# Routing weights carried with the rows of a mixture-of-experts layer, scaled on the way out of PSUM, with a new step order

**Profiler page.** How to read it: one execution, slowest core, us unless ns; L and a number is a source line. 1 busy time by engine, 2 the same in 40 slices (tenths; PEclk the granted TensorE clock), 3 DMA queues, 4 the chain that set the end, 5 groups by cost and what they waited for, 6 DMA issues and landing times.

```text
span 291.2 us, 5873 instructions
## 1 busy us (share of the span) xinstructions
PE 262.1 (90%) x1862; PEld 236.9 (81%) x1862; DVE 188.8 (65%) x577; ACT 161.3 (55%) x332; POOL 153.2 (53%) x166
## 2 busy tenths in 40 slices
PE   8699678986998999999999999999999999997850
PEld 8489468875987999889999999988888889996750
DVE  3779886757684646984556487435469635664686
ACT  1697884448966358754296457423746654322710
POOL 3440027787770233357777777777654664626300
PEclk9879797999999999999999999999999999999995
DMA  7989401111115013112231212234555442101293
GB/s 222 475 296 459 204 12 45 58 36 45 57 45 145 20 37 81 50 56 73 75 91 48 74 57 63 74 92 116 157 145 148 140 157 85 48 18 48 64 338 142
DMA packets 21408, 33.47 MB, mean 115 GB/s; under 512 B 3746, under 2 KB 14242, under 8 KB 21154
## 3 DMA queue, kind: packets, MB, share of 16 engines
q1 hardware_dynamic: 16770, 23.61, 24.7%
q0 software_dynamic: 4608, 9.48, 9.9%
HBM read 21.51 MB, written 16.85 MB: 132 GB/s over the span
## 4 chain that ended last, share of the span: by engine, by line
PE 55%; POOL 12%; DVE 12%; issue 7%; ACT 6%; DMA 5%; SPq 1%; DVEq 0%; POOLq 0%; ACTq 0%
POOL rows L440 11%; PE ps L1089 10%; PE ps L899 9%; PE ps L901 8%; PE ps L900 8%; PE ps L1022 6%; PE ps L1075 5%; PE ps L973 3%; PE ps L1051 3%; DVE xs L812 2%; ACT xn L494 2%; PE ps L988 2%; DMA xn<-res 2%; DMA xs<-in_x_dram 1%; DVE hb L830 1%
## 5 line engine op out<-in xcount | busy, mean ns | idle before, releaser
L449 POOL DMA_INDIRECT res<-late x80 | 77.3, 967 | 68.0 <-ACT late L559 50.3
L440 POOL DMA_INDIRECT rows<-xn,idx x64 | 63.8, 998 | 39.7 <-DVE scr L722 20.9
L830 DVE TENSOR_TENSOR hb<-late,ps 128x352 f32<-128x352 f32 x40 | 20.8, 520 | 46.2 <-ACT xgT_hi L546 27.3
L1089 PE MATMUL ps<-wrd,hT 128*128 x320 | 43.2, 278 | 1.9 <-DVE hT L843 1.7
L553 ACT ACTIVATE late<-ps 128x352 f32<-128x352 f32 x40 | 18.5, 464 | 46.8 <-PE ps L901 46.7
L1089 PEld LDWEIGHTS ps<-wrd,hT 128*128 128x128 f32 x320 | 39.8, 191 | 5.0 <-issue 3.9
L1022 PE MATMUL ps<-v,pT 128*128 128x128 f32 x256 | 31.7, 285 | 4.0 <-ACT pT L528 4.0
L1022 PEld LDWEIGHTS ps<-v,pT 128*128 128x128 f32 x256 | 31.1, 201 | 4.8 <-ACT pT L528 4.5
L559 ACT ACTIVATE late<-ps 128x256 f32<-128x256 f32 x40 | 15.4, 385 | 29.8 <-PE ps L1089 26.0
L899 PE MATMUL ps<-wr_hi,xgT_lo 128*128 x80 | 29.4, 367 | 0.0
L843 DVE COPY hT<-ps 128x384 f32<-128x384 f32 x40 | 22.1, 552 | 10.5 <-PE ps L1075 10.1
(11 more groups left out here) (137 smaller groups left out, 561.4 us busy)
## 6 DMA issues: line engine op xcount, KB each, us to landing
rows<-in_blank_dram SPq DMA_DIRECT2D x2, 2580.0 KB, 19.2
late<-rows SPq DMA_DIRECT2D x40, 129.0 KB, 2.3
xn<-res SPq DMA_DIRECT2D x16, 256.0 KB, 3.6
xs<-in_x_dram SPq DMA_DIRECT2D x8, 256.0 KB, 5.5
wrd<-in_w_rd_dram SPq DMA_DIRECT2D x1, 2048.0 KB, 19.3
out_dram<-xs SPq DMA_DIRECT2D x8, 256.0 KB, 3.5
late<-in_w_ru_dram SPq DMA_DIRECT2D x2, 704.0 KB, 10.6
res<-late POOLq DMA_INDIRECT x80, 2.2
```

What stands on the lines that cost most here:

```text
L440: nc.gpsimd.indirect_dma_start(out=rows[g], out_offset=bass.IndirectOffsetOnAxis(ap=idx[:, w, n:n + 1], axis=0), in_=xn[:, b, j], in_offse ...
L449: nc.gpsimd.indirect_dma_start(out=res[g], out_offset=bass.IndirectOffsetOnAxis(ap=xg[:, p % XG_RING, k, D:DX].bitcast(U32), axis=0), in_= ...
L830: nc.vector.tensor_tensor(hb[:, p % 2].rearrange("p (k i) -> p k i", k=2)[:, :, 0:I], gsil[:, p % 2], gur[:, :, I:2 * I], ALU.mult).then_i ...
L1089: ins = nc.tensor.matmul(xy[:, k * D:(k + 1) * D], hT[:, tile(p, k + c)], wrd[:, dn], start=(c == 0), stop=(c == 1), skip_group_check=True)
```

**Old kernel.**

| what | value |
|---|---|
| median of 3 runs | 293.41 us (293.3 to 293.5) |
| profiled execution | 293.04 us, span 291.2 us |
| PE (TensorE) busy | 262.1 us, 90% |
| DVE (VectorE) busy | 188.8 us, 65% |
| ACT (ScalarE) busy | 161.3 us, 55% |
| POOL (GpSimd) busy | 153.2 us, 53% |

**Computes.**

```python
xn = layernorm(x)
# attention, per batch
Q, K, V = xn @ Wq + bq, xn @ Wk + bk, xn @ Wv + bv
att = softmax(Q @ K.T / sqrt(128)) @ V
# routed experts: 8, each token goes to its best 2, intermediate width 176
scores = softmax(xn @ gate_w.T)
w = scores * in_top_2(scores)
h_e = silu(xn @ gate_e.T) * (xn @ up_e.T)
routed = sum_e w_e * (h_e @ down_e.T)
# shared expert, width 352
shared = sigmoid(xn @ sg.T) * ((silu(xn @ gate_s.T) * (xn @ up_s.T)) @ down_s.T)
out = x + att + routed + shared
```

**Change tried.**

- The scattered row gets a second extra word: the token's routing weight for this choice. VectorE writes the weights into `dest` next to the row numbers, and GpSimd copies both words into `xn` ahead of each group of scatters, for the first choice too (that copy stood at the start of the program before). The first scatter of a group now waits for the weights (all 28 routing steps), not for the slots alone (13 steps).
- ScalarE takes a pair's results out of PSUM in two activations, each with the weights as its scale, instead of one copy.
- `add_routed` is two tensor additions of 128x512 per batch, instead of eight scaled additions of 128x128.
- For the last batch, attention is added after the routed results, and each quarter of the batch is stored as soon as it is added.
- `ORDER` is new. Ahead of the first turning of routed rows (B with -1), the old list has all of attention of batches 0 and 1, the scores and three of four transposes of batch 2, the shared expert of batches 0 to 2, two of three gate and up steps of batch 3, and the transposes PX 0 to 6. The new list has attention of batches 0 and 1, the shared expert of batches 0 to 2, and PX 0 to 7. Two inverse deviations (M6 and M7) instead of one now stand between GpSimd's scatters FA1 and FB0 of group 0. The step W2 has moved from ahead of the weights of group 0 to behind them. After the last routed pair (O39) the old list has S, D, T and AV of batch 7 for TensorE; the new one has Q7, AV6, S7, G1 and G2 of batch 7, D, T and AV7.

```diff
--- before.py
+++ after.py
@@ -46,10 +46,12 @@
 WE = 4 * D
 BIG = 16384.0
 
+LATE = (7,)
+
 RING = 8
 XG_RING = 8
 YEV = 4
-DX = D + 1
+DX = D + 2
 HIDR = 4
 AHEAD = 4
 RT = 28
@@ -92,16 +94,17 @@
 
 
 ORDER = """
-    M2 N1 M1 N1 W1 M1 X1 W2 N2 W1 M1 F1 M1 P1 F1 A1 X2 F1 H1 X1 A1 F3 A2 F1 A2 F4 H2 A2 F1 A1 F2 N1 F1
-    A1 F2 H1 N1 F1 A1 F1 W1 A2 F1 A1 F1 P1 H1 A1 H1 X1 A1 H2 A1 H2 A2 M1 H1 F1 W1 A1 X1 A2 N1 H2 F2 A1
-    F1 H1 A1 F1 A1 H1 F1 P1 A1 H1 F1 A1 P1 A2 X1 H1 A1 F1 A1 H1 A2 M1 A1 H1 A5 H1 A1 F2 H1 A1 H1 A3 H1
-    A1 R1 H1 A1 R1 H1 R2 Z4 F1 A1 R1 Z1 R2 A1 Z2 R1 N1 A1 R2 P1 X1 R4 A1 F1 A1 R1 A1 Z1 F1 A1 Z1 R1 F1
-    A2 R1 H1 R2 F1 Z1 H1 A1 R1 H1 A2 F2 R2 H1 F1 R1 F1 R1 A1 R1 H1 P1 A1 H1 R2 H1 R2 A1 Z1 A1 R3 A3 P1
-    R1 A1 Z1 R1 A2 H1 A1 R1 A2 Z1 P1 Z1 R1 A2 R1 A1 Z1 H1 Z1 H1 A1 H1 Z1 R2 A1 R1 A1 H1 A1 Z1 R2 A1 R1
-    H1 Z1 H1 F1 A4 R1 H1 A1 R1 Z1 A1 Z1 A4 Y1 F1 H2 R1 H1 Z2 A1 Y1 A1 R1 A1 R2 H1 A1 R1 A1 R1 Z1 R1 Y1
-    A1 R4 A1 R2 A1 Z1 R3 A1 R6 A1 R3 Z1 A1 R1 H1 Z1 A1 R2 H1 A1 R3 A1 R2 Y1 R1 H1 R1 C1 Z1 R2 H2 A2 R1
-    C1 R1 A1 R1 H1 A1 R2 Z1 R1 Z1 R1 A1 R2 Z1 A1 Z1 R4 A1 R3 H1 R2 Z1 A1 Y1 R3 H1 R2 Z1 R2 H1 Z1 Y1 R1
-    C1 R1 Z1 A1 R1 Z1 A1 R3 A1 R6 Y1 Z1 R2 A4 Y1 A2 C1 A1 H2 A1 H1 A2 Z1 A2 Z1 A1 C2 A1 C2
+    M2 N1 M1 N2 W1 M1 X1 W1 M1 W1 X1 W1 A1 X1 M1 F3 H1 A1 H1 A1 F1 P1 A1 F1 N1 F1 A1 F1 A1 F3 X1 N1 A1
+    P1 F1 H1 A1 F1 A1 F2 A1 F3 H2 A1 F1 A1 H1 F1 A1 F2 M1 A3 N1 X1 H2 F1 H1 A2 H2 M1 A1 X1 H1 A1 H1 A1
+    F3 A2 W1 A3 F1 A1 N1 H1 A1 H1 F1 P1 F1 A1 X1 H1 F1 A1 F1 A1 N1 X1 F1 H2 F1 H1 W1 A1 H1 A1 R1 A1 P1
+    R3 Z1 R1 A1 Z1 R2 Z1 A1 R1 Z1 R1 A1 F2 Z1 H1 R2 H1 R1 Z1 R1 H1 P1 A2 Z1 F1 P1 A2 F1 A1 F1 R2 F1 Z1
+    R1 H1 A1 F1 Z1 R1 F1 R2 Z1 A1 H1 A1 Z1 R1 F1 A1 R1 Z1 F1 R2 Z1 A1 P1 A1 R2 A1 R1 A1 R1 P1 R1 A2 Z1
+    A1 Z2 H1 A1 R1 A2 H1 R1 H1 Z2 A1 Z2 H1 A1 R2 A1 H1 A1 R1 H1 Y1 R2 A2 H1 A1 R2 A1 Z1 A1 R2 A1 R1 Y1
+    R1 H1 R2 A2 R1 A2 R3 A1 H1 Z1 H1 R1 Z1 A2 H1 R2 A1 Z1 A3 H2 R2 A1 R3 A1 H1 Z1 R1 A1 R6 A1 H1 R2 A1
+    R3 A1 R3 A1 H2 A2 R1 A1 R1 A1 Z1 A1 R1 A1 H1 Z1 R1 H1 R2 A1 R4 A2 R3 A1 R2 A1 R2 Z1 R2 C1 H1 Z1 R2
+    A1 R1 A1 R1 Z1 R3 Z1 R1 H1 R2 Z1 C1 R2 A1 Y1 R2 A2 Y1 A1 R1 A1 Z1 Y2 R2 Y1 Z1 H2 A1 Z1 A1 H1 R1 A2
+    R2 H1 R1 A1 R3 C1 A1 R2 A1 R4 A1 R1 A1 R1 A3 H1 A2 Z2 A5 C1 Y1 H1 A1 C1 H1 A1 C1 A3 C1 H1 Z1 H2 Z2
+    C1 A2
 """
 
 
@@ -182,7 +185,8 @@
         steps_k = cst[:, P:P + E * KMAX]
         upto_e = cst[:, P + E * KMAX:CONSTS]
         blkno = sb("blkno", [1, NBLK])
-        dest = sb("dest", [P, K_TOP, GT], I32)
+
+        dest = sb("dest", [P, K_TOP, B * TJ, 2], I32)
         before = sb("before", [P, P], BF16)
         ones = sb("ones", [P, P], BF16)
         mhalf = sb("mhalf", [P, TJ])
@@ -268,7 +272,6 @@
         den = sb("den", [P, GT])
         rden = sb("rden", [P, GT])
         neg, growth, share = sb("neg", [P, B, TJ]), sb("growth", [P, B, TJ]), sb("share", [P, B, TJ])
-        w_a, w_b = sb("w_a", [P, B * TJ]), sb("w_b", [P, B * TJ])
 
         ps = pb("ps", [P, 8, S])
         acc, hh, xy, gur = ps[:, ACC], ps[:, HH], ps[:, XY], ps[:, GUR:GUR + 2]
@@ -399,10 +402,14 @@
                     load_rows(n + XG_RING)
                 if kind == "Y":
                     load_results(n)
-                if kind == "C":
+                if kind == "C" and n not in LATE:
                     sp.wait_ge(s_out, n + 1)
                     sp.dma_start(out_v[n], xs[:, n]).then_inc(s_store, 16)
-            sp.wait_ge(s_store, 16 * B)
+                if kind == "AA" and n in LATE:
+                    for j in range(TJ):
+                        sp.wait_ge(s_ca, TJ * n + j + 1)
+                        sp.dma_start(out_v[n, :, tile(n, j)], xs[:, n, tile(n, j)]).then_inc(s_store, 16)
+            sp.wait_ge(s_store, 16 * (B + (TJ - 1) * len(LATE)))
 
         @block.gpsimd
         def _(pool):
@@ -420,20 +427,20 @@
                 pool.wait_ge(s_suhi, 1)
                 nc.gpsimd.tensor_tensor(su_lo[:], su_raw, su_hi[:].bitcast(F32), ALU.subtract).then_inc(s_sulo, 1)
 
-            def rows_of_results(g, b0, b1, w):
-
-                at = dest[:, w].rearrange("p (b j) -> p b j", j=TJ)[:, b0 - FIRST[g]:b1 - FIRST[g]]
-                nc.gpsimd.tensor_copy(xn[:, b0:b1, :, D].bitcast(I32), at).then_inc(s_dest, 1)
+            def rows_of_results(b0, b1, w):
+
+                at = dest[:, w].rearrange("p (b j) c -> p b j c", j=TJ)[:, b0:b1]
+                nc.gpsimd.tensor_copy(xn[:, b0:b1, :, D:DX].bitcast(I32), at).then_inc(s_dest, 1)
 
             def scatter(g, half, w):
                 b0, b1 = halves(g)[half]
                 if half == 0 and w == 0:
                     pool.wait_ge(s_clear[g], 16)
-                    pool.wait_ge(s_rt, g * RT + 13)
+                    pool.wait_ge(s_rt, (g + 1) * RT)
                 if w:
                     pool.wait_ge(s_scat[g][half], 16 * TJ * (b1 - b0))
-                    rows_of_results(g, b0, b1, w)
-                    pool.wait_ge(s_dest, G + 2 * g + half + 1)
+                rows_of_results(b0, b1, w)
+                pool.wait_ge(s_dest, 4 * g + 2 * w + half + 1)
                 for b in range(b0, b1):
                     for j in range(TJ):
                         n = b * TJ + j
@@ -447,13 +454,9 @@
                 pool.wait_ge(s_yev, p + 1)
                 for k in range(2):
                     nc.gpsimd.indirect_dma_start(
-                        out=res[g], out_offset=bass.IndirectOffsetOnAxis(ap=xg[:, p % XG_RING, k, D:DX].bitcast(U32), axis=0),
+                        out=res[g], out_offset=bass.IndirectOffsetOnAxis(ap=xg[:, p % XG_RING, k, D:D + 1].bitcast(U32), axis=0),
                         in_=yev[:, p % YEV, k], in_offset=None).then_inc(s_oz[p % YEV], 16)
 
-            pool.wait_ge(s_dloaded, 16)
-            for g in range(G):
-                rows_of_results(g, FIRST[g], FIRST[g + 1], 0)
-            pool.wait_ge(s_dest, G)
             for kind, n in STEPS:
                 if kind == "M":
                     inverse_deviation(n)
@@ -556,8 +559,10 @@
                 act.wait_ge(s_rdn, p + 1)
                 if p >= YEV:
                     results_sent(act, p - YEV)
-                nc.scalar.activation(yev[:, p % YEV], xy[:, 0:2 * D].rearrange("p (k d) -> p k d", k=2),
-                                     ACT.Copy).then_inc(s_yev, 1)
+                for k in range(2):
+                    ins = nc.scalar.activation(yev[:, p % YEV, k], xy[:, k * D:(k + 1) * D], ACT.Identity,
+                                               scale=xg[:, p % XG_RING, k, D + 1:DX])
+                ins.then_inc(s_yev, 1)
 
             for kind, n in STEPS:
                 if kind == "WT":
@@ -756,8 +761,10 @@
                 step(21)
                 nc.vector.reciprocal(rden[:, 0:gt], den[:, 0:gt]).then_inc(s_rt, 1)
                 step(26)
-                nc.vector.tensor_tensor(w_a[:, ts], e_a[:, 0:gt], rden[:, 0:gt], ALU.mult).then_inc(s_rt, 1)
-                nc.vector.tensor_tensor(w_b[:, ts], e_b[:, 0:gt], rden[:, 0:gt], ALU.mult).then_inc(s_rt, 1)
+                if g == 0:
+                    dve.wait_ge(s_dloaded, 16)
+                for w, e_of in ((0, e_a), (1, e_b)):
+                    nc.vector.tensor_tensor(dest[:, w, ts, 1].bitcast(F32), e_of[:, 0:gt], rden[:, 0:gt], ALU.mult).then_inc(s_rt, 1)
 
             def routed_lo(part):
                 dve.wait_ge(s_wrhi, part + 1)
@@ -792,27 +799,26 @@
                 ins.then_inc(s_cs, 1)
 
             def add_attention(b):
+                if b in LATE:
+                    dve.wait_ge(s_out, b + 1)
+                else:
+                    dve.wait_ge(s_cs, b + 1)
+                dve.wait_ge(s_pinv, b + 1)
                 dve.wait_ge(s_av, b + 1)
-                dve.wait_ge(s_cs, b + 1)
-                dve.wait_ge(s_pinv, b + 1)
                 for j in range(TJ):
-                    ins = nc.vector.scalar_tensor_tensor(out=xs[:, b, tile(b, j)], in0=bank("AV", b)[:, tile(b, j)], scalar=pinv[:, b % 2, j:j + 1],
-                                                         in1=xs[:, b, tile(b, j)], op0=ALU.mult, op1=ALU.add)
-                ins.then_inc(s_ca, 1)
+                    nc.vector.scalar_tensor_tensor(out=xs[:, b, tile(b, j)], in0=bank("AV", b)[:, tile(b, j)], scalar=pinv[:, b % 2, j:j + 1],
+                                                   in1=xs[:, b, tile(b, j)], op0=ALU.mult, op1=ALU.add).then_inc(s_ca, 1)
 
             def add_routed(b):
                 dve.wait_ge(s_back[b], 16 * K_TOP)
-                dve.wait_ge(s_ca, b + 1)
-                dve.wait_ge(s_rt, (group_of_batch(b)[0] + 1) * RT)
-                for w, (w_of, done) in enumerate(((w_a, s_c1), (w_b, s_out))):
+                if b in LATE:
+                    dve.wait_ge(s_cs, b + 1)
+                else:
+                    dve.wait_ge(s_ca, TJ * (b + 1))
+                for w, done in enumerate((s_c1, s_out)):
                     if w:
                         dve.wait_ge(s_c1, b + 1)
-                    for j in range(TJ):
```

(15 more changed lines are left out.)

**Effect.** The kernel now needs 3.4% more time.

The changed kernel takes 304.15 us (median of 4 runs, 301.65 to 305.6) against 293.46 us for the kernel before on the same chip: a ratio of 1.0337, with a 95% interval of 1.0283 to 1.0391. It is slower by 10.7 us. The profiled execution is the one of 305.6 us, with a span of 303.5 us; its differences are compared with the span of before, 291.2 us, so 12.3 us are to be found.

What follows compares the result with a forecast made beforehand. TensorE was taken as the bound from 90 us, with group 0's scatters and VectorE's last sums bounding the ends. TensorE's end moves +7.9 (3.7 + 6.5, less 2.3), the tail gains 5.8: about +2, 293.4 to 295.3 us, range 291.0 to 298.5.

Steps and rivals of the forecast that it cites:

- The moved work: Behind the first routed pair: TensorE does about 6.5 us of score, gate and up, and transpose work there, less one PX.
- The end: After TensorE's last matmul: the tail of 9.5 us becomes about 3.7, four scaled additions and a store; gain 5.8 us.
- The first pair: Front of the kernel: the first routed pair, turned at 89.81 us before, moves to about 93.5 us.
- The wait: GpSimd's group 0 scatters: waiting for the weights, ready at 44.3 us without the split, starts them 2.5 us later.
- The second inverse deviation and the copies: Ahead of the first routed pair: together they add about 1.5 us.
- The later idle time: TensorE's 6 us of later idle: the fuller order fills perhaps 2.3 us of it.
- The way to the other side: Routing of group 0 comes 2 us or more earlier, TensorE loses almost nothing: about 290.5 us; faster had 0.29.

**Why the prediction was wrong.**

**Which way, and how far.** A slower kernel was forecast, by 2 us, with a range of 291.0 to 298.5 us; it took 304.15 us against 293.46, slower by 10.7 us (12.3 us in the profiled spans, as the profiled execution is the slowest of the four). The way was right, the size was not, and the time lies outside the range. Two steps failed: the clock behind TensorE's idle gap was put at nothing, and the idle time behind the first routed pair was said to shrink.

**The main cause, as measured.** The new order moves 32 matmuls and transposes of TensorE behind the first routed pair without making that pair any earlier. The old code with the new order alone took 303.32 us (ratio 1.0296, interval 1.0263 to 1.0330), and TensorE was busy 192.75 us behind the first pair at the full clock, where it had been 186.26. The second cause is the wait of GpSimd's scatters for the routing weights: with only that wait undone (rows then travel without their weights, and the results stay unweighted) the changed kernel took 300.67 us, ratio 1.0229 instead of 1.0337. Between the medians the wait cost 3.5 us; in the profiled spans it is 5.0 us of the 12.3, and 7.3 are left for the order and the rest.

**The moved work was right.** It was priced at 6.5 us, from matmuls of 0.23 us. It measured 6.5 us in the kernel with the order alone and 6.8 us with the wait undone.

**The end was right.** The tail behind TensorE's last matmul was to shrink by 5.8 us and shrank by 5.5 (9.48 to 3.95). Plain sums and attention last give this only together with an order that ends the routed pairs early: the same code kept a tail of 8.8 to 9.0 us under the old order, and the new order with the old code had one of 6.8 us.

**The first pair was a little late, by terms that came out otherwise.** It was forecast at 93.5 us and came at 94.28. The wait was to start the scatters 2.5 us later, and they started 3.55 us later (45.25 against 41.70): VectorE wrote the last weight by 44.34, as forecast, but that time was compared with the start of the first scatter, and the step from the last result to the first scatter, the copy of 0.20 us and 0.57 us behind it among it, was left out. The second inverse deviation and the copies were to add 1.5; the two inverse deviations took 2.97 us where the one took 1.05. Each trace also has one slow scatter, 2.67 us before and 2.31 us after, where 0.96 is normal. They can move the pair by 1.7 and 1.3 us, so it is in part luck that the miss is only 0.8 us. TensorE was to idle about 10 us ahead of the pair; it idled 11.8 us from the start of the scatters on, against 7.5.

**The clock was left out: 3.9 us.** The prediction spoke of an idle TensorE ahead of the pair and priced the idle time and the moved work, but not the clock behind the idle time. TensorE waited 2.92 us for the rows, and its granted clock was 0.50 in the windows from 96 to 104 us; behind the first pair it was busy 196.84 us, against 192.75 to 193.05 in the two kernels with the same work, a gap of 0.81 to 0.82 us there and a clock of 1.00. The Trainium skill, "TensorE: Matmul & The Clock Gate", section "What's actually happening", says that the throttled state is the default and activity releases it, and that the gate passes half or all of the pulses; the two levels in these windows, 0.50 and 1.00, agree.

**The later idle time went the other way: +2.8 us instead of -2.3.** This step had no row behind it. It said that more work behind the first pair would fill the gaps there. What matters is where the work stands: in the kernel before, six matmuls of a gate and up step lay between the first pair's products and the turning of its hidden rows; in the new order nothing does, and TensorE waits 1.44 us for ScalarE's silu and VectorE's product. Its waits for that product behind the first pair grew from 1.5 to 3.9 us. The same thing, stronger, broke an attempt at repair: with the old order put back ahead of the first pair only and the wait undone, the pair was at 90.02 us and the tail at 3.9 us, yet TensorE idled 8.1 us between 90 and 130 us, and the kernel took 300.49 us.

**The sum.** Forecast: 3.7 + 6.5 - 2.3 - 5.8 = 2.1. Measured: 4.5 + 6.6 + 3.9 of clock + 2.8 of idle time - 5.5 = 12.3. The clock and the idle time are 9.0 of the 10.2 us by which the two differ. (The forecast's own additions are a little off: 2.5 and 1.5 make 4.0 and not 3.7, and 293.4 with 2.1 is 295.5 and not 295.3.)

**The way to the other side did not open.** A faster kernel needed the routing of group 0 to come 2 us or more forward. The last slots were ready at 40.81 us, against 40.84 before, and in four other traces with the new order later still (41.7 to 43.2).

**Order and code do not add up.** The new code with the old order took 306.12 us (ratio 1.0382), so the order is not the only cause. There the later scatters delayed the inverse deviation of batch 6, which stands behind 16 of them in GpSimd's queue; ScalarE stood 10.71 us before the normalisation that needs it, and TensorE waited up to 9.8 us for scores. In the changed kernel TensorE's longest wait for an exponential ahead of the first pair is 3.3 us, and so order and code, which cost 3.0% and 3.8% each by itself, cost 3.4% together. With the wait undone the kernel with new code and old order took 300.02 us, and most of what it still lost lies at the weights of group 1, whose exponential held up ScalarE's queue for 3.56 us.

**What the ScalarE work costs is not separated.** Two scaled activations take 0.63 us for a pair where one copy took 0.385, and table loads rose from 27 to 30. Under the old order and without the wait, TensorE's idle time behind the first pair is 3.9 us longer than before; 2.5 us of it is the one wait behind that exponential, and about 1.4 us are left for the split eviction and all other parts. A run with the single copy alone was not made. The Trainium skill, "ScalarE: Activation LUTs", section "What ACT_TABLE_LOAD costs", gives 1283 ns for a load, and every load in these traces is 1.28 us; the page also adds a drain, but here the load at 107.97 us is followed by an exponential at 109.26, so the measurement decides for 1.28 us alone.

**What stays open.** That the slow clock follows from the idle gap is read from the traces and not shown by a repair. 44 empty matmuls in the gap moved the slow stretch and shortened it (202.89 us behind the pair instead of 205.27), but 303.70 us against 304.15 is within the spread of the runs. How much of the first pair's delay the order causes by itself is open too: the slots of group 0 were ready at different times, up to 2.4 us apart, in traces with the same list ahead of them.

**What to carry to other kernels.**

When engines share one fitted list of steps, a new wait in one queue must be followed to everything that stands behind it in that queue, and in the queues of those that wait for it: here the wait held GpSimd's scatters back by 3.5 us and cost 3.5 us of the time under one order, and 5.0 and 6.1 us under another. Work of the bounding engine that is moved behind a wait costs its whole length unless the wait gets shorter by as much. Price a long idle gap of TensorE with the half clock that can follow it, and take gains from "fuller" stretches only where a row shows a gap that the moved work stands in front of.

**What the runs showed that was not expected.**

- A gap of 2.92 us ahead of the first pair was followed by about 10 us at a granted clock of 0.50; a gap of 0.82 us at the same place was followed by 1.00 throughout.
- The changed kernel spread from 301.65 to 305.6 us over its four runs, with a mean clock of 0.952 to 0.965, and its fastest run had the highest clock; the kernel before spread over 1 us.
- A single GpSimd scatter of a normal 0.96 us took 2.0 to 2.7 us in a few places, once in the kernel before too (2.67 us), and a copy of 0.2 us once took 2.03 us.
- With the new list of steps the last slots of group 0 were ready at 40.8 to 43.2 us in five profiled executions, with the same steps ahead of them. The granted clock from 20 to 24 us was 1.00 in the three earliest and 0.50 to 0.52 in the two latest. A difference of 1 or 2 us at the first pair between two single traces is therefore no price of an edit.
